# CIN tower on one core: three highs, lows one product later, layer 0 of the next block in front of layer 2

**Trace summary.** One profiled execution on the slowest core, in us unless ns is written; L12 is line 12 of the kernel. 1 busy time (PEld: TensorE's weight loads), 2 busy tenths in 40 slices (PEclk: granted clock), 3 DMA queues, 4 the chain that ended last, 5 costly groups with the idle time before them and its releaser, 6 DMA issues.

```text
span 713.3 us, 7612 instructions
## 1 busy us (share of the span) xinstructions
PE 671.3 (94%) x2047; PEld 371.9 (52%) x2047; DVE 576.1 (81%) x371; ACT 241.7 (34%) x314; POOL 322.4 (45%) x207
## 2 busy tenths in 40 slices
PE   6677989999989998999989998999989998999998
PEld 6533545555445545555545545555555544554455
DVE  7755969988799959897899959896989969994680
ACT  1223324251353225141443226242433235233321
POOL 6473883168455952188456852141222312230220
PEclk9888999999999999999999999999999999999999
DMA  7799959975599529974699429973799339930000
GB/s 206 177 245 236 249 156 237 238 192 166 118 229 235 168 77 236 235 211 124 152 233 238 145 75 236 235 209 101 171 232 245 114 95 240 247 82 0 0 1 0
DMA packets 50391, 121.01 MB, mean 170 GB/s; under 512 B 11234, under 2 KB 22844, under 8 KB 50261
## 3 DMA queue, kind: packets, MB, share of 16 engines
q1 hardware_dynamic: 42839, 115.88, 64.9%
q10 hardware_dynamic: 3212, 3.77, 1.6%
q0 software_dynamic: 4320, 1.11, 1.6%
HBM read 118.17 MB, written 4.91 MB: 173 GB/s over the span
## 4 chain that ended last, share of the span: by engine, by line
PE 69%; DVE 6%; DMA 6%; ACT 6%; issue 5%; SPq 5%; ACTq 1%; POOL 1%; DVEq 0%; POOLq 0%
PE banks L1103 65%; DVE prod L999 5%; SPq L516 3%; DMA x0b<-x_dram 3%; ACT high L783 3%; ACT banks L740 2%; DMA w_rows<-in_L_rec_w_dram 2%; DVE sums L919 1%; PE banks L1209 1%; DMA x_dram<-turned 1%; ACTq L462 1%; PE banks L1203 1%; PE banks L1202 1%; POOL low L622 1%; SPq L509 1%
## 5 line engine op out<-in xcount | busy, mean ns | idle before, releaser
L1103 PE MATMUL banks<-prod,w_whole 128*128 128x512 f32 (+1 forms) x928 | 432.2, 601 | 11.0 <-DVE prod L999 10.7
L999 DVE TENSOR_TENSOR prod<-x0rep,banks 128x2048 f32<-128x2048 f32 (+1 forms) x161 | 360.1, 2266 | 66.0 <-ACT banks L740 45.3
L622 POOL TENSOR_TENSOR low<-prod,high 128x1024 fp32r<-128x1024 f32 x64 | 158.6, 2478 | 316.0 <-ACT high L783 240.4
L1103 PEld LDWEIGHTS banks<-prod,w_whole 128*128 128x128 f32 (+1 forms) x928 | 176.6, 192 | 179.0 <-issue 158.5
L609 POOL DMA_INDIRECT emb<-in_tbl_dram,ids_sb x135 | 162.9, 1207 | 52.8 <-issue 32.4
L783 ACT ACTIVATE high<-prod 128x1024 fp32r<-128x1024 f32 x128 | 133.0, 1053 | 151.7 <-DVE prod L999 76.9
L1103 PE MATMUL banks<-high,w_high 128*128 128x512 f32 x256 | 124.3, 566 | 14.8 <-ACT high L783 14.6
L950 DVE TENSOR_TENSOR low<-prod,high 128x1024 fp32r<-128x1024 f32 x64 | 91.4, 1428 | 11.4 <-ACT high L783 10.5
L1103 PE MATMUL banks<-low,w_high 128*128 128x512 f32 x256 | 89.6, 441 | 2.9 <-DVE low L950 2.9
L1103 PEld LDWEIGHTS banks<-high,w_high 128*128 128x128 f32 x256 | 46.9, 190 | 80.1 <-issue 50.2
L740 ACT ACTIVATE banks<-banks,bias 64x512 f32<-64x512 f32 (+1 forms) x80 | 49.7, 647 | 99.7 <-PE banks L1103 98.8
(11 more groups left out here) (78 smaller groups left out, 182.2 us busy)
## 6 DMA issues: line engine op xcount, KB each, us to landing
x0rep<-x_dram SPq DMA_DIRECT2D x312, 256.0 KB, 10.7
x0b<-x_dram SPq DMA_DIRECT2D x49, 468.0 KB
x0a<-x_dram SPq DMA_DIRECT2D x7, 468.0 KB
emb<-in_tbl_dram,ids_sb POOLq DMA_INDIRECT x135
x_dram<-turned SPq DMA_DIRECT2D x12, 156.0 KB
w_cols<-in_L_rec_w_dram ACTq DMA_DIRECT2D x1, 760.5 KB
w_rows<-in_L_rec_w_dram ACTq DMA_DIRECT2D x1, 760.5 KB
x_dram<-turned ACTq DMA_DIRECT2D x4, 156.0 KB
```

What stands on the lines that cost most here:

```text
L622: pool.tensor_tensor(low[:, g.low_slot[k], :], prod[:, g.slot + k, :], high[:, g.high_slot[k], :].bitcast(F32), ALU.subtract).then_inc(s_l ...
L999: dve.tensor_tensor(dst, in0, in1, ALU.mult).then_inc(s_prod, 1)
L1103: mm = pe.matmul(z[l][:, cols], weights, data[:, cols], start=start, stop=stop)
```

**Old kernel.**

| what | value |
|---|---|
| median of 3 runs | 719.97 us |
| profiled execution: time, span | 715.07 us, 713.3 us |
| PE (TensorE matmul) busy | 671.3 us, 94% |
| DVE (VectorE) busy | 576.1 us, 81% |
| POOL (GpSimd) busy | 322.4 us, 45% |
| ACT (ScalarE) busy | 241.7 us, 34% |
| mean granted TensorE clock | 0.983 |
| DMA packets | 121.01 MB, mean 170 GB/s |

**Computes.**

```python
e = stack([tbl_f[ids[:, f]] for f in range(39)], axis=1)         # 512 x 39 x 16
x0 = xk = e
for idx, (W, b) in enumerate(params):                            # W: 39 x 39|64|64 x 128
    z = relu(einsum('bhd,bkd,hks->bsd', x0, xk, W) + b[None, :, None])
    if idx != 2:
        xk = z[:, :64, :]
        direct.append(z[:, 64:, :])
    else:
        direct.append(z)
logit = sum(concatenate(direct, axis=1), axis=-1)                # 512 x 256
h = maximum(concatenate([logit, dense_ctx], axis=1) @ W_top1 + b_top1, 0)
h = maximum(h @ W_top2 + b_top2, 0)
y = h @ W_top3
```

**Modification.** The ring of highs has three places in place of two, and both rings start at their first place at the start of each layer. VectorE makes the low of a group one product behind it, not two. All four groups of the next block's layer 0 stand at the end of layer 1, where three did and the fourth stood behind the second group of layer 2. The sum over `direct01` is issued before the first product of layer 2, not behind it. The transposed x0 has half as much room and is written to DRAM in two stages, and the transposes of the next batch tile stand at groups 2, 4, 7 and 9, not 4, 6, 8 and 10.

```diff
-H_RING, L_RING = 2, 3
-LOW_LAG, PASS_LAG = 2, 2
-AHEAD, REST_AT = 3, 2
+H_RING, L_RING = 3, 3
+LOW_LAG, PASS_LAG = 1, 2
+AHEAD = 4
...
-TURN_AT = {4 + 2 * r: r for r in range(4)}
+TURN_AT = {2: 0, 4: 1, 7: 2, 9: 3}
+STAGE_AT = 6
...
     def half(b):
-        two = layer(2, b)
-        return two[:REST_AT] + layer(0, b + 1)[AHEAD:] + two[REST_AT:] + with_next(b + 1)
+        return layer(2, b) + with_next(b + 1)
...
         one, zero = layer(1, b), layer(0, b + 1)
-        return one[:-1] + zero[:1] + one[-1:] + zero[1:AHEAD]
+        assert len(zero) == AHEAD
+        return one[:-1] + zero[:1] + one[-1:] + zero[1:]
...
-        turned = sb("turned", [P, 2 * D * BB])
-        x0t = turned[0:F, :].rearrange("p (i d b) -> p i d b", i=2, d=D)
+        turned = sb("turned", [P, D * BB])
+        x0t = turned[0:F, :].rearrange("p (i d b) -> p i d b", i=2, d=D // 2)
...
+            def write_stage(t, h):
+                sp.wait_ge(s_x0t, t * (D // 4) + 2 * h + 2)
                 for i in range(2):
-                    write_block(bt, i, rounds)
+                    for twice in (1, 0):
+                        sp.dma_start(block_rows(t * 2 + i)[twice * F:(twice + 1) * F, h * BANK:(h + 1) * BANK],
+                                     x0t[:, i].rearrange("p d b -> p (d b)")).then_inc(s_dram, 16)
...
                     for t in g:
                         load_x0rep(b + 1, t)
+                    if turned is not None and at == STAGE_AT:
+                        write_stage(turned, 0)
                 if turned is not None:
-                    write_x0(turned, (turned + 1) * (D // 4))
-                    sp.wait_ge(s_dram, turned * 64 + 32)
+                    write_stage(turned, 1)
+                    sp.wait_ge(s_dram, turned * 128 + 32)
...
-                            user = run.nth_back(split, n, k, H_RING)
+                            user = run.high_user(n, k)
...
                         if r == 0:
-                            act.wait_ge(s_dram, before * 64 - 32)
+                            act.wait_ge(s_dram_first, 2 * 16)
+                        if r % 2 == 0:
+                            act.wait_ge(s_dram, before * 128 - 96 + 32 * r)
                         copy_x0t(r, before * (D // 4))
...
+                    if g.layer == 2 and g.tiles[0] == 0:
+                        sum01(run.block(n))
...
-                    if not run.prologue and l == 2 and g.tiles == GROUPS[l][0]:
-                        sum01(b)
```

More of the change, by code:

```diff
@@ L158, in apart @@
         return [Group(groups[0].layer, (t,), groups[0].block) for t in groups[0].tiles] + groups[1:]
-    prologue = apart(layer(0, 0)) + apart(layer(1, 0)) + layer(0, 1)[:AHEAD]
+    prologue = apart(layer(0, 0)) + apart(layer(1, 0)) + layer(0, 1)
     body = half(0) + half(1)
@@ L169, in cin_tower @@
             g.slot = 2 * (n + ahead) % P_RING
-        highs_before = lows_before = 0
-        if groups is prologue:
-            highs_before, lows_before = -n_tiles(prologue, split) % H_RING, -n_tiles(prologue, cut) % L_RING
         for g in groups:
+            if g.tiles[0] == 0:
+                highs = lows = 0
             for k, t in enumerate(g.tiles):
                 if split(g.layer, t):
-                    g.high_slot[k] = highs_before % H_RING
-                    highs_before += 1
+                    g.high_slot[k] = highs % H_RING
+                    highs += 1
                 if cut(g.layer, t):
-                    g.low_slot[k] = lows_before % L_RING
-                    lows_before += 1
+                    g.low_slot[k] = lows % L_RING
+                    lows += 1
         assert not n_tiles(groups[-max(LOW_LAG, PASS_LAG):], cut)
-    assert n_tiles(body, split) % H_RING == 0 and n_tiles(body, cut) % L_RING == 0
     class Run:
@@ L212, in count, with back, high_user, low_user @@
             return first + n_tiles(self.groups[:n + 1], what) - rest
[L214 to L220, removed]
+        def back(self, n, k, fits):
+            for m in range(n, -1 if self.prologue else -len(pairs) - AHEAD, -1):
+                for i in reversed(range(len(self.same(m).tiles) if m < n else k)):
+                    if fits(self.same(m), i):
                         return m, i
             return None
-        def last_user(self, n, slot):
[L226 to L230, removed]
+        def high_user(self, n, k):
+            slot = self.groups[n].high_slot[k]
+            return self.back(n, k, lambda g, i: g.high_slot.get(i) == slot)
+        def low_user(self, n, k):
+            slot = self.groups[n].low_slot[k]
+            return self.back(n, k, lambda g, i: g.low_slot.get(i) == slot)
+        def last_user(self, n, slot):
+            return self.back(n, 0, lambda g, i: g.slot + i == slot)
         def same(self, m):
@@ L274, in cin_tower @@
         emb = sb("emb", [P, F, D])
-        turned = sb("turned", [P, 2 * D * BB])
-        x0t = turned[0:F, :].rearrange("p (i d b) -> p i d b", i=2, d=D)
+        turned = sb("turned", [P, D * BB])
+        x0t = turned[0:F, :].rearrange("p (i d b) -> p i d b", i=2, d=D // 2)
+        x0t_first = [block[0:F, :].rearrange("p (d b) -> p d b", d=D) for block in (turned, x0b[:, 0, :])]
         dense_t = turned[MAPS:MAPS + DENSE, 0:B]
@@ L561, in one_half @@
                 b = run.b0 + i
-                for n, g in zip(run.find(2, i), GROUPS[2]):
+                for at, (n, g) in enumerate(zip(run.find(2, i), GROUPS[2])):
                     sp.wait_ge(s_prod, run.products(n))
@@ L579, in _ @@
             one_half(run, 0, None)
-            sp.wait_ge(s_prod, run.products(run.find(0, 1)[-1]))
+            sp.wait_ge(s_prod, run.products(-1))
             direct = P - MAPS
@@ L617, in lows_of @@
                     if pool_low(g.layer, t):
-                        user = run.nth_back(cut, n, k, L_RING)
+                        user = run.low_user(n, k)
                         if user:
@@ L685, in copy_x0t @@
                 act.wait_ge(s_turned, before + r + 1)
-                act.activation(x0t[:, :, 4 * r:4 * r + 4, :].rearrange("p i d b -> p d i b"),
+                act.activation(x0t[:, :, 4 * (r % 2):4 * (r % 2) + 4, :].rearrange("p i d b -> p d i b"),
                                spare[r % 2][0:F, :].rearrange("p (d i b) -> p d i b", d=4, i=2),
@@ L700, in copy_turns @@
                     act.wait_ge(s_turned, r + 1)
-                    act.activation(x0t[:, i, dims, :], bank[0:F, :].rearrange("p (d b) -> p d b", b=BB), ACT.Copy
+                    act.activation(x0t_first[i][:, dims, :], bank[0:F, :].rearrange("p (d b) -> p d b", b=BB), ACT.Copy
                                    ).then_inc(s_x0t, 1)
@@ L706, in write_rows @@
                 for twice in (1, 0):
-                    act.dma_start(block_rows(i)[twice * F:(twice + 1) * F, :], x0t[:, i].rearrange("p d b -> p (d b)")
+                    act.dma_start(block_rows(i)[twice * F:(twice + 1) * F, :], x0t_first[i].rearrange("p d b -> p (d b)")
                                   ).then_inc(done, 16)
```

**Effect.** The kernel now needs 3.1% more time.

The kernel after takes 741.51 us (median of 4 runs, 739.12 to 743.82) against 719.67 us before in the same runs (4, 717.44 to 720.01): a ratio of 1.031, 95% interval 1.027 to 1.035. It is 22 us slower.

The account below looks back on a forecast made before the run. The prediction took TensorE, busy 94% of the span, as the bound. Winning 6 us of waits for highs in mid-body and losing 2 us at the ends gave net 4 to 5 us: 715.0 us, range 708 to 723.

Parts of the forecast that it names:

- the terms of the sum: TensorE's waits for highs: 6 us won in the middle of bodies, 2 us lost at the ends, net 4 to 5 us.
- the early low: VectorE's lows made one product earlier: no cost in the net 4 to 5 us, named only in the slower case.
- the wait at the end of a body: End of prologue and three bodies: TensorE waits 2.5 us for layer 2's first high, not 2.1, four times; 2 us lost.
- the stated way to the other side: Lows tie VectorE closer to TensorE; products 1.5 us late in eight blocks, 12 us more, 727 us; chance of slower 0.18.
- The wait for the highs in the middle of a body: Three blocks in the middle of a body: TensorE's wait of 2.1 us each for ScalarE's highs goes, 6 us won.
- The sum over the direct rows: VectorE, before layer 2's first product: its 1.92 us fit into 5.76 us of idle time, so later products come earlier.
- the staged writes: Writes of the transposed x0 to DRAM in two stages: cost perhaps nothing.

**Why the prediction was wrong.**

The main cause is the low, which VectorE now makes one product behind its tile and not two. Put alone into the kernel before, this takes the time from 719.8 to 741.0 us, as much as the whole change (741.5). It is not the only loss. With the low two products behind again and the rest of the change kept, the kernel took 732.9 us against 720.8, where the terms of the sum had promised 4 to 5 us less. Only with the evacuation of layer 0 at the end of a body put off behind the second group of layer 2 as well does the rest of the change win: 709.7 us. Two steps failed, then: the early low, put at nothing, and the wait at the end of a body, put at 2 us.

- **The early low had no term in the sum.** The sum went over TensorE's waits and ScalarE's queue; VectorE's products came in only as earlier. The early low was the stated way to the other side, 1.5 us late in each of eight blocks, 727 us in all, with a chance of 0.18. The direction was named there, but the mechanism, lows tied closer to TensorE, was not what the trace shows. It shows the order: layer 1's last product, without which TensorE may not write layer 0's banks, gets a low of 1.2 us in front of it, and TensorE waits 1.87 us for it, where it had been ready 2.7 us early. Counted from the same place of layer 1 it ends 4.6 us later than before. Holding back that one low, with the evacuation put off, cut the wait from 1.87 to 0.73 us and the time from 731.2 to 717.1 us. Of the other 3.5 us, 1.3 are layer 0's product, stretched beside GpSimd, and 2.2 are one product fewer in hand: at the start of layer 1 VectorE comes to a low whose high is not there yet and stands still for 3.47 us, where it had made one product more and waited 0.80 us. This is read from the timelines; no run isolated it.
- **The size of the early low.** In the trace of the kernel after: six waits of 1.87 us are 11.2 us, two stretches at the lower clock behind them 2 x 1.7 us, eight waits behind layer 2's stacked tile 6.3 us. Together 20.9 us; with the early low alone in the kernel before the time grew by 21.2 us, and its trace has the same three terms.
- **The wait for the highs in the middle of a body goes.** Right: the 1.93 us are gone. With the lows two products behind, the stretch from layer 1's stacked tile to layer 2's takes 43.6 us there, 2.7 less than before, where 2.1 were forecast. In the kernel after the early low ate this gain: 47.0 us.
- **At the end of a body ScalarE evacuates layer 0 before the first high.** Right in kind, and the wait itself well sized: four of 2.63 us, forecast 2.5. Mis-sized was the loss, 2 us in all, because each was set against an old wait of 2.1 us. In the kernel before, the waits for highs in these four places are 0.4 us at the end of the prologue, 1.9 at that of the first two bodies and 2.3 at the third's, 6.4 us together; after, with the shorter waits behind them, 12.0. That is 5.6 us lost, and it undoes the gain in the middle: TensorE's whole wait for highs is 14.6 us before and after. The sum also left out the clock. With the lows two products behind, three of the four waits of 2.63 us were followed by about 6 us at a granted clock of 0.73 to 0.77. Of the 12 us by which that kernel is slower than the one before, about 8 go with the clock, 0.960 to 0.966 in the timed runs against 0.970 to 0.979 (an estimate, 0.0115 x 725 us). There, putting the evacuation off behind the second group's high brought 732.9 down to 709.7 us; with the early low still in, 741.5 down to 731.2.
- **The sum over the direct rows costs nothing in front of layer 2.** Consistent with the trace: VectorE waits for ScalarE there anyway, and the first product follows 0.5 us behind the sum. It was not tried by itself, nor were the staged writes. VectorE's waits for loads of x0b rose from 9.8 to 18.6 us in the kernel after, but they are 19.3 us in the kernel that takes 709.7 us, so they do not make the loss.

What stays open: the two faults, the early low and the evacuation at the end of a body, do not add up in the median times. Mending the low alone won 8.6 us, the evacuation alone 10.4, both 31.8. In the profiled executions they nearly add up: 16.1, 11.5 and 29.4 us, from 739.1. What differs is the granted clock of the timed runs: 0.960 to 0.966 with the low alone mended, where the profiled execution has 0.973, 0.972 to 0.976 with neither and 0.975 to 0.982 with both mended. At 720 us a hundredth is about 7 us. Why fewer waits left the clock lower in the first of these was not found.

**What to carry to other kernels.**

When helper work is moved earlier in an engine's queue, list what now stands behind it and which of that another engine waits for: the price is paid there, also where the engine is idle a fifth of the time. A lag clamped at a loop's end is a different schedule from the one inside the loop and has to be costed by itself. On a kernel that keeps TensorE busy, a wait of two microseconds can cost nearly twice its length, since the clock may fall behind it: here 1.7 us more behind two of six waits of 1.87 us.

**What the hardware showed.**

In the kernel after, a VectorE product with both operands in SBUF, started while GpSimd made a low, took 3.56 us in place of 2.28: it started at 170.20, GpSimd ended at 171.60, and 171.60 + 2.28 is near its end at 173.76. The products of the same size with one operand in PSUM took 2.29 us at most in both kernels, also beside GpSimd. In the kernel before, where VectorE's product came first (165.08 to 167.36), it was GpSimd that took longer, 3.29 us in place of 2.38:

```profile
166.33 3.29 POOL L622 TENSOR_TENSOR low<-prod,high 128x1024 fp32r<-128x1024 f32 x1 [0.35 <-PE banks L1103]
```

The Trainium skill, in "SBUF — State Buffer", section "Who interferes with whom", says that a VectorE instruction with two SBUF inputs and a GpSimd instruction that reads SBUF share one read interface, and that whichever issues first makes the other wait. The trace agrees, in both directions.

TensorE's granted clock fell to 0.71 behind one wait of 1.87 us of the kernel after and stayed at 1.00 behind an equal one a block earlier. Behind its four waits of 2.63 us it stayed at 1.00, while in the kernel with the lows two products behind it fell to 0.73 to 0.77 behind three of four equal ones. Behind waits of 0.73 us in front of layer 0 it stayed at 1.00 in the window read. The length of a wait alone does not settle it, then. Holding back the one low won 14 us, of which 6 x 1.14 = 6.8 us are waits; the other half goes with a mean granted clock of 0.978 to 0.985 in place of 0.966 to 0.972 in the timed runs.
